# Four attention layers laid out as one unrolled plan, with the layer norm and router logits that follow moved into it

**Profiler page.** The page is one execution under the profiler, slowest core; times in us unless marked ns, Lnnn a source line. Parts: engine busy times, 40 slices in busy tenths (PEclk is TensorE's granted clock), DMA queues, the critical chain, the costliest instruction groups (busy, mean ns, idle before and its releaser), DMA issues. The chain is left out here.

```text
span 3110.7 us, 50276 instructions
## 1 busy us (share of the span) xinstructions
PE 2681.0 (86%) x15668; PEld 2195.9 (71%) x15668; DVE 1264.7 (41%) x3556; ACT 1208.5 (39%) x3049; POOL 188.0 (6%) x216
## 2 busy tenths in 40 slices
PE   5999996999979589679999999999869589999894
PEld 4888885677656467467877887787657478888762
DVE  4555554222243422443434433433432444545514
ACT  3767773111122212133333333333312157777620
POOL 0000000111000034100000000000024200000000
PEclk9999996999989789879999999999869789999897
DMA  6656565122231112210000000000222365656300
GB/s 177 155 138 155 138 148 208 60 82 92 68 146 39 56 41 66 63 43 6 10 5 10 5 10 5 5 10 0 119 69 65 115 158 143 158 137 158 78 1 24
DMA packets 151247, 246.32 MB, mean 79 GB/s; under 512 B 14512, under 2 KB 129792, under 8 KB 148480
## 3 DMA queue, kind: packets, MB, share of 16 engines
q1 hardware_dynamic: 142128, 220.46, 25.6%
q0 software_dynamic: 9024, 24.65, 2.5%
HBM read 186.07 MB, written 58.98 MB: 79 GB/s over the span
## 5 line engine op out<-in xcount | busy, mean ns | idle before, releaser
L749 PE MATMUL bank<-arena 125*112 125x64 f32 (+4 forms) x4704 | 571.5, 257 | 6.1 <-DVE on L929 5.4
L749 PEld LDWEIGHTS bank<-arena 125*112 125x112 f32 x4704 | 531.0, 178 | 13.5 <-DVE on L929 6.8
L732 PEld LDWEIGHTS bank<-ident,arena 112*125 112x125 f32 x2352 | 370.5, 189 | 117.6 <-ACT arena L953 38.3
L732 PE MATMUL bank<-ident,arena 112*125 112x112 f32 x2352 | 381.3, 270 | 32.5 <-ACT arena L953 32.5
L894 DVE CUSTOM_DVE_ANT_0 arena<-bank,maskf 112x375 f32<-112x375 f32 x512 | 280.2, 547 | 280.7 <-PE bank L720 261.8
L953 ACT ACTIVATE arena<-arena,mx 112x375 f32<-112x375 f32 x512 | 310.9, 607 | 23.6 <-DVE mx L894 17.7
L953 ACT ACTIVATE arena<-bank,mx 112x375 f32<-112x375 f32 x272 | 156.1, 574 | 340.2 <-DVE mx L898 340.2
L898 DVE TENSOR_REDUCE mx<-bank 112x1 f32<-112x375 f32 x272 | 148.3, 548 | 275.1 <-PE bank L724 274.4
L992 ACT ACTIVATE arena<-bank 125x336 f32<-125x336 f32 x512 | 230.2, 450 | 72.9 <-PE bank L732 68.8
L720 PE MATMUL bank<-kS,qS 128*112 128x376 f32 x512 | 237.4, 464 | 17.0 <-DMA kS<-key_halves 15.7
L724 PE MATMUL bank<-arena 128*112 128x375 f32 x576 | 230.4, 488 | 13.4 <-ACT arena L953 13.4
(11 more groups left out here) (192 smaller groups left out, 3545.3 us busy)
## 6 DMA issues: line engine op xcount, KB each, us to landing
kS<-key_halves SPq DMA_DIRECT2D x256, 188.0 KB, 5.0
qS<-query_halves SPq DMA_DIRECT2D x128, 224.0 KB, 4.3
arena<-in_ctxT SPq DMA_DIRECT2D x64, 376.0 KB, 3.0
key_halves<-arena SPq DMA_DIRECT2D x64, 376.0 KB, 4.8
arena<-in_f_out SPq DMA_DIRECT2D x22, 768.0 KB, 4.4
query_halves<-arena SPq DMA_DIRECT2D x32, 448.0 KB, 2.8
arena<-in_f_up SPq DMA_DIRECT2D x4, 2816.0 KB, 19.4
arena<-results SPq DMA_DIRECT2D x20, 448.0 KB, 7.8
```

The source lines that it names most:

```text
L732: m = pe.transpose(bank[2 + g % 2][0:KT, k * S:(k + 1) * S], prv[:, g % 2, k * KT:(k + 1) * KT], ident[0:S, 0:S])
L749: m = pe.matmul(bank[ob][0:S, col:col + wide], pTv[:, g % 2, k, :], Vv(bb, t.W)[:, k, h * dh:h * dh + wide], start=(k == 0), stop=(k == NK ...
```

**Old kernel.**

- runs: 3110.34, 3115.48, 3116.5 us, median 3115.48
- profiled execution: 3112.47 us, span 3110.7 us
- TensorE busy: 2681.0 us, 86% of the span
- VectorE, ScalarE, GpSimd busy: 1264.7, 1208.5, 188.0 us
- mean granted TensorE clock: 0.924 of full

**Task.**

```python
x = x + _L0_xattn_ref(_layernorm(x, axis=-1), ctx_1024, ctx_1024, ..., mask_1x1xSxS2_ik0)
x = x + _L0_ffn_ref(_layernorm(x, axis=-1), L0_ffn_router_DE, ...)
x = x + _L1_xattn_ref(_layernorm(x, axis=-1), ctx_1024, ...)
x = x + _L1_ffn_ref(_layernorm(x, axis=-1), L1_ffn_gate_w, ...)
...

def _L0_xattn_ref(q, k, v, W_q, b_q, W_k, b_k, W_v, b_v, W_o, b_o, mask):
    qh = (q @ W_q.T + b_q).reshape(Bq, Sq, H, d_k).transpose(0, 2, 1, 3)
    kh = (k @ W_k.T + b_k).reshape(Bq, Sk, H, d_k).transpose(0, 2, 1, 3)
    vh = (v @ W_v.T + b_v).reshape(Bq, Sk, H, d_k).transpose(0, 2, 1, 3)
    scores = jnp.einsum('bhqd,bhkd->bhqk', qh, kh) / math.sqrt(d_k)
    scores = jnp.where(mask == 0, jnp.float32(-jnp.inf), scores)
    attn = jax.nn.softmax(scores, axis=-1)
    context = jnp.einsum('bhqk,bhkd->bhqd', attn, vh)
    return context.transpose(0, 2, 1, 3).reshape(Bq, Sq, D) @ W_o.T + b_o

def _L0_ffn_ref(x_bsD, router_DE, ...):
    scores_aE = x_aD @ router_DE
    vals_aK, idx_aK = jax.lax.top_k(scores_aE, K)
    gates_Ea = jax.nn.sigmoid(masked_aE).T
    routed_in_EaD = gates_Ea[:, :, None] * x_aD[None, :, :]
    mid_EaF = silu(einsum('ead,edf->eaf', routed_in_EaD, w1_eDF)) * einsum('ead,edf->eaf', routed_in_EaD, w3_eDF)
    ...
```

**Patch.** The plan covers all 16 batches and is unrolled; the loops and their register arithmetic are gone. The products of the next batch, and the late products of the batch before, are spread by estimated cost over the 15 or 16 heads of a batch. In layers 0 and 3 a turn follows its scores by three heads instead of two, with three probability buffers, and every fourth turned head is copied out by VectorE instead of ScalarE. The second layer norm of each layer is done in the plan, two batches at a time: its statistics, then 15 small VectorE steps, one behind each head, with a Newton iteration for the inverse root in place of ScalarE's, then the normalised rows, their transposes on TensorE and the router logits of the pair. GpSimd's queue stores the tokens of each pair. The barrier between layer norm and expert stage is gone. In layer 0 the gate is carried to the slots of the expert blocks and applied to both halves of the expert's hidden products instead of to the tokens.

```diff
--- before.py
+++ after.py
 PR_AT = after(SM_AT, 2 * SK)
-PT_AT = after(PR_AT, 2 * SK)
+PT_AT = after(PR_AT, 3 * SK)
 QM_AT = after(PT_AT, 2 * NKT * S)
 KT_AT = after(QM_AT, 2 * 16 * S)
...
+        self.lag, self.NR = (3, 3) if self.stack else (2, 2)
+        self.NV, self.NS = (8, 8) if self.H == 1 else (2, 2)
+        self.moe = L < 3
+        self.G = B * self.H
+        self.plan = self.numbered(self.steps())
...
+    def late(self, b, norm):
+        gen = lambda kind, o=0: ("gen", kind, b, o, 0)
+        out = []
+        if self.a["wo"]:
+            out += [(gen("t", o), 0.44, norm + 2) for o in range(0, self.NO, 4)]
+            out += [(gen("o"), self.NO * 0.43, norm + 3)]
+        out += [(("stats", b), 0, norm)]
+        if b % 2:
+            out += [(("ln", b // 2, i), 0, norm) for i in range(LN_STEPS + 1)]
+            out += [(gen("n"), 0.44, norm + 1)]
+            if self.moe:
+                out += [(gen("r"), 0.8, norm + 2)]
+        return out
...
-        plan = [] if self.stack else self.proj(0)
-        if self.halves:
-            plan = [("ctx", 0)] + plan + [("ctx", 1)]
-        nxt, done = self.proj(1), []
-        for g in range(2 * H + 3):
-            if g == H:
-                plan += nxt
-                nxt = self.proj(2) if self.stack and not last else []
-            if g < 2 * H:
+    def steps(self):
+        H, G, lag = self.H, self.G, self.lag
+        extras = [[] for _ in range(G + lag + 40)]
+        def spread(items, first, count):
+            total = sum(c for _, c, _ in items)
+            done = 0.0
+            last = first
+            for step, cost, earliest in items:
+                slot = max(first + int(done / total * count) if total else first, earliest,
+                           last + (step[:2] == ("gen", "o")))
+                extras[slot].append(step)
+                last = slot
+                done += cost
+        def follow(b, items):
+            at = next(k for k, e in enumerate(extras) if ("stats", b) in e)
+            for step, _, _ in items:
+                at += 2 if step[1] == "r" else 1
+                extras[at].append(step)
+        ahead = []
+        if H > 1:
+            a, c = self.proj(0)
+            ahead = [s for s, _, _ in a + c]
+            for b in range(B):
+                w = b * H
+                items = []
+                if b + 1 < B:
+                    pre, post = self.proj(b + 1)
+                    items += pre
+                else:
+                    post = []
+                if b:
+                    done = self.late(b - 1, w + lag)
+                    cut = done.index((("stats", b - 1), 0, w + lag)) + 1
+                    spread(items + done[:cut] + post, w, H - 1)
+                    follow(b - 1, done[cut:])
+                else:
+                    spread(items + post, w, H - 1)
+            done = self.late(B - 1, G + lag)
+            cut = done.index((("stats", B - 1), 0, G + lag)) + 1
+            spread(done[:cut], G + lag, 1)
+            follow(B - 1, done[cut:])
+        else:
+            for b in range(2):
+                pre, post = self.proj(b)
+                ahead += [s for s, _, _ in pre + post]
+            for b in range(B):
+                if b + 2 < B:
+                    pre, post = self.proj(b + 2)
+                    extras[b] += [s for s, _, _ in pre + post]
+                if b >= lag + 1:
+                    for s, _, e in self.late(b - lag - 1, b):
+                        extras[e].append(s)
+            for b in range(B - lag - 1, B):
+                for s, _, e in self.late(b, b + lag + 1):
+                    extras[e].append(s)
+        plan = ahead
+        for g in range(len(extras)):
+            if g < G:
+                plan.append(("scores", g))
+            if lag <= g < G + lag:
+                plan.append(("turn", g - lag))
+            if lag < g <= G + lag:
+                plan.append(("pv", g - lag - 1))
+                if (g - lag - 1) % H == H - 1:
+                    plan.append(("norm", (g - lag - 1) // H))
+            plan += extras[g]
+        return plan
...
+                elif kind == "n":
+                    pe.wait_ge(ln.xn, (2 * L + 1) * (B // 2) + b // 2 + 1)
+                    for c in range(ND):
+                        for bb in (b - 1, b):
+                            at = (c * 2 + bb % 2) * S
+                            m = pe.transpose(dst[:, at:at + S], xnr(t, bb)[:, c * P:(c + 1) * P], ident[0:S, 0:S])
+                else:
+                    freed(pe, t, t.gen_index("n", b))
+                    if b == 1:
+                        pe.wait_ge(loaded[f"r{L}"], 16 * (2 if L == 2 else 1))
+                    for bb in (b - 1, b):
+                        for c in range(ND):
+                            m = pe.matmul(dst[0:S, bb % 2 * E:(bb % 2 + 1) * E], xnT[:, c, bb * S:(bb + 1) * S],
+                                          wR[:, c, :], start=(bb % 2 + c == 0), stop=(c == ND - 1),
+                                          skip_group_check=True)
...
+        def turned_on_vector(t, g):
+            return not t.stack or g % 4 == 3
...
+            def row_norm(pair, i):
+                at = ln.at(2 * L + 1)
+                two = slice(2 * pair, 2 * pair + 2)
+                var, u, y, a = mv[:, two, 1], newton[:, :, 0], rstd[:, two], newton[:, :, 2]
+                half = newton[:, :, 1]
+                before = [("stats", 2 * pair), ("stats", 2 * pair + 1)] + \
+                     [("ln", pair, j) for j in range(1, LN_STEPS)]
+                dve.wait_ge(ln.dve, at + t.row_steps[before[i]])
+                if i < 2:
+                    b = 2 * pair + i
+                    ins = dve.bn_aggr(mv[:, b, :], stats[:, b, :])
+                elif i == 2:
+                    ins = dve.tensor_scalar(u, var, EPS, None, ALU.add)
+                elif i == 3:
+                    ins = dve.tensor_scalar(half, u, -0.5, None, ALU.mult)
+                elif i == 4:
+                    ins = dve.tensor_scalar(y.bitcast(I32), u.bitcast(I32), -0.5, float(0x5f3759df), ALU.mult, ALU.add)
+                elif i < 14 and i % 3 == 2:
+                    ins = dve.tensor_tensor(a, y, y, ALU.mult)
+                elif i < 14 and i % 3 == 0:
+                    ins = dve.tensor_tensor(a, a, half, ALU.mult)
+                elif i < 14:
+                    ins = dve.scalar_tensor_tensor(out=y, in0=a, scalar=1.5, in1=y, op0=ALU.add, op1=ALU.mult)
+                elif i == 14:
+                    ins = dve.scalar_tensor_tensor(out=nmr[:, two], in0=mv[:, two, 0], scalar=-1.0, in1=y,
+                                                   op0=ALU.mult, op1=ALU.mult)
+                else:
+                    if t.moe and pair >= 2:
+                        f = ffn[L]
+                        dve.wait_ge(f.x_stored[pair % 2], f.x_stored0 + 16 * (pair // 2))
+                        dve.wait_ge(t.gen_ready, t.g0 + t.gen_index("n", 2 * pair - 3) + 1)
+                    for b in (2 * pair, 2 * pair + 1):
+                        ins = dve.tensor_scalar(xnr(t, b), xb(b), rstd[:, b:b + 1], nmr[:, b:b + 1], ALU.mult, ALU.add)
+                    ins.then_inc(ln.xn, 1)
+                    return
+                ins.then_inc(ln.dve, 1)
...
-            def exponentials(i, g):
-                bb, h = g // H, g % H
-                at = i * (2 * H) + t.h0
-                act.wait_ge(t.maxed, at + g + 1)
-                act.wait_ge(t.pt_psum, at + g - 1)
-                if h == 0:
-                    act.wait_ge(t.norm, i * 2 + bb - 1 + t.n0)
...
+            def exponentials(g):
+                b, h = g // H, g % H
+                act.wait_ge(t.maxed, t.h0 + g + 1)
+                if g >= t.NR:
+                    act.wait_ge(t.pt_psum, t.h0 + g - t.NR + 1)
+                if h == 0 and b >= t.NS:
+                    act.wait_ge(t.norm, t.n0 + b - t.NS + 1)
                 src = sm[:, g % 2, :] if t.masked else bank[g % 2][0:S, 0:SK]
-                act.activation(pr[:, g % 2, :], src, ACT.Exp, bias=mx[:, g % 2:g % 2 + 1], scale=-1.0,
-                               accum_out=sums[:, bb, h:h + 1]).then_inc(t.probs, 1)
+                act.activation(pr[:, g % t.NR, :], src, ACT.Exp, bias=mx[:, g % t.NR:g % t.NR + 1], scale=-1.0,
+                               accum_out=row_sum(t, b)[:, h:h + 1]).then_inc(t.probs, 1)
...
+                elif s[0] == "scores" and s[1] < t.lag:
+                    exponentials(s[1])
+                elif s[0] == "turn":
+                    g = s[1]
+                    if not turned_on_vector(t, g):
+                        turned(g)
+                    if g + t.lag < t.G:
+                        exponentials(g + t.lag)
...
+        def store_tokens(pool, t, f):
+            for pair in range(B // 2):
+                pool.wait_ge(ln.xn, (2 * t.L + 1) * (B // 2) + pair + 1)
```

(119 more changed lines are left out.)

813 lines of the change are left out of this document (353 added, 460 removed).

**Predicted.** The prediction took TensorE to bound the attention layers, with ScalarE full too where heads run without products. It summed 64 us idle time, 6 clock and 58 between stages to 128: 3115 - 128 = 2987 us, range 2915 to 3060.

**Outcome.** Run time went down by 6.3%.

The changed kernel took 2919.45 us (2917.46 to 2920.79, 4 runs) against 3115.44 us of the kernel before on the same chip: a ratio of 0.9367, 95% interval 0.9355 to 0.938. That is 196 us less, inside the forecast range of 2915 to 3060 but near its edge, 68 us under the forecast of 2987. The profiled execution has a span of 2915.7 us, 195.0 less than before.

A forecast was written before the change was run, and what follows sets the result against it.

The forecast's parts named there:

- TensorE bounds the attention layers: Layers 0, 3 and 2: TensorE is busy 394.68 of 421, 394.31 of 419 and 819.60 of 876 us, near full clock.
- ScalarE is a second bound of the heads: Heads without products: ScalarE is full too, so moving products between heads shrinks only idle time, not their cost.
- Only idle time can be won in the loops, 60% of 107 us, and 6 us of clock: Layers 0, 3 and 2: of 26, 25 and 56 us idle, 64 us are won, plus 6 us of clock.
- Between attention and experts 58 us net: Serial layer norm and logits after attention go: 16 us net in each of layers 0, 1, 2, about 10 in layer 3.
- about 9 us of TensorE work coming back in each layer: Attention loops: logits (12.11 us) and transposes (estimated 7 us) from the serial piece return at full clock, about 9 us.
- The last pair's chain behind the last head: End of attention: the last pair still needs its chain of small VectorE steps, about 5 us.
- The other side: Program fetching and layer norm steps cost 768 heads 0.1 us each, 77 against 58 us gained: about 3134 us; slower 0.05.

**Why the change gained 196 us, and where the forecast of 128 went short.**

The main cause is the new order of the work inside the attention layers. With the same unrolled program, and with the layer norm behind the last head in both, the attention of layers 0, 2 and 3 took 1770 us in the old order and 1653 us in the new one: 117 us, of which 72 are idle time of TensorE and 45 busy time. (The old order had the shorter lead of two heads and all copies on ScalarE; undone in the changed kernel, these made no difference.) Half of the idle time, 35 us, is one wait: the output product of a batch stood straight behind the transposes that it needs, and TensorE waited 37.1 us in 48 waits for ScalarE to copy them out; with a head in between, it waited 1.8 us. Two further parts of the order were tried alone. When the scores of a pair of batches wait until the last head of the pair before is through, the kernel is 53 us slower. When the products of a batch stand together instead of being spread over its heads, it is 57 us slower. These two and the wait above are not shares of the 117 us: the wait comes back in neither of the two runs, and in layers 0 and 3 the two together cost more than the whole old order (31.4 against 26.6 us, and 32.4 against 26.5).

The rest of the account against the kernel before: unrolling at an unchanged order 29 us, all in layers 0 and 3; layer 1's loop without layer norm 13.7 us (164.6 to 150.9); the serial layer norm and logits behind attention 77.6 us; and the price of doing them inside the loops, 41.7 us the other way. 117 + 29 + 14 + 78 - 42 = 196 us. Of the 29 us, 18 are TensorE's wait for the first exponentials of a pair: the kernel before loaded ScalarE's function table in every round, 1.28 us each time, and the unrolled program loads it once a layer. The others are mostly busy time, at a higher clock: TensorE was busy at a granted clock of 0.50 for 46 us of layers 0 and 3 with the loops and for 20 without.

Point by point:

- **TensorE bounds the attention layers.** The forecast read this from a TensorE that was busy 94% of the stretch. It holds: after the change it is busy 406.90 of the 422.5 us of layer 0, and 13.7 us of the rest lie ahead of the first head.
- **ScalarE is a second bound of the heads.** The forecast read this from a ScalarE busy 1.99 of 2 us. It does not bind: heads without products take 1.08 us whether ScalarE makes every copy of the transposed probabilities or leaves one in four to VectorE and idles for 0.32 us. With a lead of two heads and all copies on ScalarE the kernel took 2917.7 us, as fast as the changed one. Two engines can be full in one window because one is the bound and the other needs just as long. The forecast counted this relief, and the lead of three heads, among the sources of its gain; they gave nothing.
- **Only idle time can be won in the loops, 60% of 107 us, and 6 us of clock.** This is the step that failed, in size: the forecast took 70 us from the loops, and with the layer norm steps left out of them the four came down from 1963.8 to 1804.2 us, by 160. The 90 us between the two are three terms.
  - Idle time: in layers 0, 2 and 3 it fell by 89 us and not by 64. From the first head on it was 111 us before and is 24 us in the changed kernel, so four fifths of it went and not 60%. The 32 us ahead of the first head stayed (34 after).
  - Busy time: taken as fixed but for 6 us of clock, it fell by 57 us for the same 11264 matmuls (1656.2 to 1599.0; in the changed kernel to 1613.7, with 196 matmuls more). The output product of a batch in layer 2 shows one reason: 16 matmuls took 6.68 us behind the empty end of a pair, at a granted clock of 0.50, and 3.66 us between two heads at full clock. By the Trainium skill (TensorE: Matmul & The Clock Gate, section What's actually happening), the array is clocked at 1.2 GHz after it has been idle and at 2.4 GHz when it has been busy. The trace agrees: in layer 2 the clock is at 0.50 behind the idle end of that pair and 1.00 between the heads. TensorE was busy at a granted clock of 0.50 for 93.5 us in the three layers before and for 33.4 without the layer norm steps; as such work takes about half the time at full clock, the clock is worth some 30 of the 57 us, an estimate. Where the other 27 come from stays open.
  - Layer 1: the forecast had no term for its loop, which got 13.7 us shorter. At the pairs' ends TensorE had waited there for the exponentials, 10.1 us in eight waits, and these are gone.
- **Between attention and experts 58 us net.** The serial pieces shrank by 21.8, 19.7, 22.9 and 13.2 us. The forecast of about 9 us of TensorE work coming back in each layer was right for layers 0 and 2 (the loops got 8.5 and 7.1 us longer) and too high for layer 3 (2.1). It missed layer 1: there the loop got 24 us longer, more than the 19.7 us saved behind it. With one head a batch, a step of layer norm has little to hide behind, and TensorE waits for the normalised rows:

```profile
PE bank L717 <- DVE xn L952: 12.0, 7, 2.5
```

  (The waits in the attention of layer 1 after the change: engine, tile and line, what it waited for, us in total, times, longest.) Net the move of the layer norm is worth 35.9 us and not 58, and 20 of the missing 22 us are layer 1's. The last pair's chain behind the last head was put at 5 us; from its statistics to its logits it took 7.5.
- **The other side.** The forecast feared that fetching the unrolled program and the many short VectorE steps would slow each head by 0.1 us. They do not: heads without products run at 1.08 us in both kernels, the instruction queues' packets took 0.4% of the DMA engines' time, and the layer norm inside the loop costs layers 0, 2 and 3 together 17.7 us, about 0.02 us a head. By the Trainium skill (Runtime: NRT & Kernel Launch, section Instruction fetch mechanics), straight code is fetched ahead and the fetch is mostly hidden, while a branch to code that isn't loaded stalls the engine. The trace agrees with the first part by that pace of 1.08 us in the unrolled program. The second part no run here shows: the 2 us a round that the loops' removal gave in layers 0 and 3 go mostly with ScalarE's table load.

The kernel gained 22 us less than forecast by the layer norm and 90 us more in the loops, which makes the 68 us. The direction was forecast by a mechanism that held. That the range held is luck in part: the two errors took from each other, and with the layer norm's 58 us in full the kernel would have come to about 2897 us, an estimate, below the range's lower end of 2915.

**What to carry to other kernels.**

A "busy" engine is not an engine at its peak: before counting busy time as fixed, compare the same instructions in a dense and in a sparse stretch, since where a pipeline runs empty it can cost a slower clock besides its idle time. Where one engine carries two kinds of work, thread the one through the other, put other work between a product and the copy that it waits for, and let the line run on across batch borders; here that was worth 117 us of 1770. When two parts of a change are undone one at a time and their costs happen to add up to the whole, check by layer and by wait whether they are its parts. Before blaming a loop's instructions, look for what each round does again: here it was a table load. A short serial chain was cheap between long independent steps and cost its full latency elsewhere: inside layers with 16 heads a batch it cost 2 to 9 us, in the layer with one head 24 us, and at the end of the layer 7.16 us for each pair.

**What the runs showed of the hardware.**

- Behind 4 us at a pair's end in layer 2 in which TensorE was busy for 1.65 us, the granted clock was 0.50 although work had begun again; the output product of 16 matmuls took 6.68 us there, and 3.66 us at a granted clock of 1.00.
- Small VectorE operations on two columns took 0.16 to 0.17 us each, and a dependent chain of them advanced by 0.20 us a step.
- A load of ScalarE's function table took 1.28 us. With hardware loops it came once a round, 30 times in the four attention layers, and once a layer in the unrolled program. Where TensorE waited for the exponential behind it, the wait was 1.74 us, and 0.30 us without the load; in layer 2, where it ran beside products, nothing was gained.
